# Writing out the loops over rounds and spans in a four-layer graph network

**Profiler page.** One profiled execution on the slowest core, in us unless ns is written; L12 is line 12 of the kernel. 1 busy time (PEld: TensorE's weight loads), 2 busy tenths in 40 slices (PEclk: granted clock), 3 DMA queues, 4 the chain that ended last, 5 costly groups with the idle time before them and its releaser, 6 DMA issues. The chain is left out here.

```text
span 1415.3 us, 25334 instructions
## 1 busy us (share of the span) xinstructions
PE 1128.2 (80%) x7716; PEld 791.6 (56%) x7716; DVE 924.8 (65%) x2891; ACT 531.3 (38%) x1234; POOL 542.8 (38%) x785
## 2 busy tenths in 40 slices
PE   8999999999999995899928663055966875886793
PEld 5565656566665653899926552044644654564561
DVE  3676868677676764126266777625777776776776
ACT  3444444444444441131304443762332332332331
POOL 2343333343343431002033666623543552552653
PEclk9999999999999995565658776556566566565555
DMA  4020201011010001100010000273433353344221
GB/s 133 1 65 1 64 0 64 18 46 50 15 64 0 20 1 58 32 0 0 0 71 30 30 0 0 49 283 125 105 95 117 87 113 118 87 84 147 53 62 45
DMA packets 53060, 82.56 MB, mean 58 GB/s; under 512 B 14903, under 2 KB 27591, under 8 KB 52455
## 3 DMA queue, kind: packets, MB, share of 16 engines
q1 hardware_dynamic: 50374, 80.43, 20.1%
q10 hardware_dynamic: 2592, 0.97, 0.3%
HBM read 58.24 MB, written 8.81 MB: 47 GB/s over the span
## 5 line engine op out<-in xcount | busy, mean ns | idle before, releaser
L294 POOL TENSOR_TENSOR zh<-z,h 128x512 f32<-128x512 f32 x64 | 95.2, 1488 | 245.0 <-ACT z L237 245.0
L1619 PE MATMUL ps<-x_near,wh 128*32 128x64 f32 x2048 | 78.0, 296 | 57.4 <-DVE x_near L1504 54.7
L375 DVE SCALAR_TENSOR_TENSOR n_pre<-ps,b_hh,r 128x512 f32<-128x512 f32 x80 | 59.6, 745 | 83.9 <-ACT r L235 83.3
L1415 ACT ACTIVATE ps<-ps,bias 128x64 f32<-128x64 f32 x128 | 37.1, 290 | 178.1 <-PE ps L1619 178.1
L235 ACT ACTIVATE r<-ps,b_rz 128x512 f32<-128x512 f32 x80 | 55.0, 687 | 118.4 <-PE ps L504 118.4
L385 DVE TENSOR_TENSOR n<-n,z 128x512 f32<-128x512 f32 x80 | 70.4, 880 | 43.9 <-ACT n L247 43.1
L1619 PEld LDWEIGHTS ps<-x_near,wh 128*32 128x32 f32 x2048 | 49.3, 149 | 87.6 <-DVE x_near L1504 80.2
L1454 POOL TENSOR_TENSOR x_near<-x_near,coefs 128x64 f32<-128x64 f32 x124 | 40.3, 325 | 143.5 <-DVE x_near L1536 73.1
L1470 POOL TENSOR_TENSOR sums<-sums,far 128x256 f32<-128x256 f32 (+7 forms) x116 | 88.0, 759 | 17.2 <-DVE sums L1562 17.2
L237 ACT ACTIVATE z<-ps,b_rz 128x512 f32<-128x512 f32 x80 | 55.0, 688 | 82.2 <-PE ps L508 82.2
L504 PE MATMUL ps<-agg_sb,w_both 128*128 128x512 f32 x160 | 83.0, 600 | 0.0
(11 more groups left out here) (216 smaller groups left out, 2773.8 us busy)
## 6 DMA issues: line engine op xcount, KB each, us to landing
coefs<-near_coefs SPq DMA_DIRECT2D x16, 320.0 KB, 7.1
coefs<-near_coefs SPq DMA_DIRECT2D x16, 288.0 KB, 7.3
h_in<-in_x_fm SPq DMA_DIRECT2D x16, 256.0 KB
x_rows<-in_x_nm SPq DMA_DIRECT2D x16, 256.0 KB
adj<-in_adj_nm SPq DMA_DIRECT2D x16, 256.0 KB, 8.9
X<-in_x_nm SPq DMA_DIRECT2D x8, 512.0 KB, 4.3
x_in<-X SPq DMA_DIRECT2D x16, 256.0 KB, 2.4
staged<-X SPq DMA_DIRECT2D x8, 512.0 KB, 3.4
```

The source lines that it names most:

```text
L294: nc.gpsimd.tensor_tensor(zh[:, s, :], z[:, s, :], src[:, s, :], ALU.mult).then_inc(zh_ready, 1)
L375: nc.vector.scalar_tensor_tensor(out=n_pre[:, s, :], in0=ps[:, HN[s], :], scalar=b_hh[:, 2:3], in1=r[:, s, :], op0=ALU.add, op1=ALU.mult). ...
L1619: one = nc.tensor.matmul(ps[rows, bank, column], wh[:, which, rows], moving, start=False, stop=True, skip_group_check=True)
```

**Timings so far.**

| what | value |
|---|---|
| median of 3 runs | 1416.15 us (1415.11 to 1417.57) |
| profiled execution | 1417.21 us, span 1415.3 us |
| instructions in the trace | 25334 |
| TensorE busy (PE) | 1128.2 us, 80% |
| VectorE busy (DVE) | 924.8 us, 65% |
| ScalarE, GpSimd busy | 531.3 us, 542.8 us (38% each) |
| mean granted TensorE clock | 0.752 |

**Task.**

```python
x = layernorm(x + L0(x))   # 5 rounds: aggregate over edges, then a GRU cell
x = layernorm(x + L1(x))   # two graph convolutions on five groups of joints (25 nodes), fused by a softmax
x = layernorm(x + L2(x))   # graph attention: masked softmax, h' = att @ (h W), layer norm, gelu
x = layernorm(x + L3(x))   # a scan over the 128 nodes, one after another:

def step(h, i):            # L3; norm_adjT = adj^T / degree
    x_par = einsum('bj,bjd->bd', norm_adjT[:, i], h)      # sees the nodes already rewritten
    r, z = sigmoid(split(x_i @ W_ioux.T + b_ioux + x_par @ W_iouh.T + b_iouh))
    hc = tanh(x_i @ W_coux.T + b_coux + x_par * r @ W_couh.T + b_couh)
    h[:, i] = z * x_par + (1 - z) * hc
```

**Modification.** In the group convolution, the attention, the end of the attention and the scan, the hardware loops of all engines become loops of the program that writes the kernel, so that every round and every span has instructions of its own and all counts and addresses are constants. The order of the work on each engine stays. The first layer's loop over pairs of tiles stays a hardware loop. SyncE's part of the scan was already written out. The same edit is made in 19 places; these are the ones of the scan, and one of each other kind:

```diff
# group convolution, attention, end of attention (sync, scalar, gpsimd, vector, tensor)
-            with dve.Fori(0, ROUNDS) as it:
+            for it in range(0, ROUNDS):
...
-            with act.Fori(1, ROUNDS) as it:
+            for it in range(1, ROUNDS):
                 normalise(it)
                 lay(it - 1)
...
# scan
-            with act.Fori(0, P // SPAN) as span:
+            for span in range(0, P // SPAN):
...
-            with pool.Fori(0, P // SPAN) as span:
+            for span in range(0, P // SPAN):
...
-            with dve.Fori(0, P // SPAN) as span:
+            for span in range(0, P // SPAN):
...
-            with pe.Fori(0, P // SPAN) as span:
+            for span in range(0, P // SPAN):
```

More of the change, by code:

```diff
@@ L619, in _ @@
             sp.dma_start(dram["inverse_n"], node_degree[:]).then_inc(inverse_stored, 16)
-            with sp.Fori(0, ROUNDS) as it:
+            for it in range(0, ROUNDS):
                 for s in range(SLOTS):
@@ L636, in _ @@
             act.wait_ge(fuse_ready, 1)
-            with act.Fori(0, ROUNDS) as it:
+            for it in range(0, ROUNDS):
                 for s in range(SLOTS):
@@ L663, in _ @@
             nc.gpsimd.memset(ones_q[:], 1.0).then_inc(ones_set, 1)
-            with pool.Fori(0, ROUNDS) as it:
+            for it in range(0, ROUNDS):
                 for s in range(SLOTS):
@@ L761, in _ @@
             pe.wait_ge(w_in, 32)
-            with pe.Fori(0, ROUNDS) as it:
+            for it in range(0, ROUNDS):
                 for s in range(SLOTS):
```

**Effect.** Faster: a run takes 1.3% less time than it did.

The changed kernel takes 1396.45 us (median of 4 runs, 1396.14 to 1400.73) against 1415.89 us before (4 runs, 1415.11 to 1417.57): a ratio of 0.9868, 95% interval 0.9847 to 0.9889, 19.4 us less. The profiled execution of the changed kernel is its slowest of the four, 1400.73 us with a span of 1398.9 us, so that its trace has 16.4 us of the gain. The edit stands in 20 places of the source, one more than was counted ahead of the prediction.

The account below looks back on a forecast made before the run. The prediction took the loop-turn cost on the engine others wait for, VectorE at the scan's turns, as what can be won: 12.4 us there plus 1 to 2 us elsewhere, giving 1402 us, range 1394 to 1411 us.

Parts of the forecast that it names:

- The pauses: Scan's three turns: VectorE's unexplained idle time before a span's first copy, TensorE waiting; about 3.9, 4.8, 3.7 us, 12.4 us together.
- the branch and the fetch of the loop's first instructions: VectorE at the scan's turns: what the prediction took its unnamed gap for, 4.41 us at the first turn.
- The attention's turn: Attention stage: VectorE goes from one round to the next at 778 us without any gap, so the loops give little.
- Register arithmetic and the smaller turns: Waits' counts and the smaller turns: mostly done while engines stand waiting, so an estimated gain of 1 to 2 us.
- The feared pauses inside the spans: Rival: fetching longer straight code pauses each of four spans 4.5 us, 18 us, time 1422 us; slower by over 0.2%: 0.06.

**Why the prediction was right, and where its sum was short.**

**The main cause.** VectorE's way back to the start of its loop over the scan's spans stopped it for 4.4 to 4.8 us at each of three turns, with TensorE and the first node of the span waiting behind it. With this one loop written out and all others kept, the kernel took 1397.15 us; with all written out and this one kept, 1416.7 us, which is the time of the kernel before (ratio 1.0008, 0.9983 to 1.0032). The whole change took 1396.45 us.

**The pauses: right, and their sum right partly by luck.** The prediction took, at each turn, the smaller of VectorE's unexplained idle time and TensorE's wait for it: 3.9, 4.8 and 3.7 us, 12.4 us in all. From TensorE's first base product to the transposes that had waited, the three turns lost 3.97, 4.13 and 4.16 us, 12.3 us. TensorE's waits of 3.94, 6.23 and 3.71 us went away whole, but its work ahead of the transposes did not keep its length. At the middle turn it took 3.55 us at a granted clock of 1.00 before and 5.65 us at 0.58 after, so that TensorE itself now set the start, and 4.13 us were won where the prediction had 4.83; at the third turn it was 0.45 us shorter (5.76 and 5.31 us). The two misses nearly cancel. This work at the middle turn, before and after (stretch, length, busy times with their counts, TensorE's granted clock, DMA share, GB/s):

```profile
1179.30:1182.85 3.55, 3.55 (x100) 2.92 (x100) 3.12 (x12) 0.59 (x1) 2.90 (x5) 1.00 0.60 201
```

```profile
1177.54:1183.19 5.65, 5.65 (x100) 4.51 (x100) 4.84 (x15) 0.58 (x1) 2.67 (x5) 0.58 0.74 260
```

**What stops VectorE: the way back, and with it a fetch.** The prediction named the branch and the fetch of the loop's first instructions. With a loop of two turns and two spans in each, only the span that begins with a way back has the pause (4.33 us), and the one inside the body, with the same register arithmetic, has none. The traces' DMA packets bear the fetch out. In the kernel before and in the runs that kept the loop there are ten pauses, of 3.76 to 4.83 us. In each, one packet of 8 KB on an instruction queue (q14) starts 1.65 to 2.77 us after VectorE's last operation, and VectorE's copy begins 1.70 to 1.81 us after that packet has landed. So the pauses differ by when the packet comes. At the eight turns without a way back, no packet moves on that queue from 1 us before the normalisation's end to 3 us after the copy's start. The record doesn't name the engine that a packet is for; this is told from the times alone. The queues with their packets, MB and share, in VectorE's pause before (1072.54 to 1076.95 us) and from the same place after (1073.61 to 1077.50 us):

```profile
q1 hardware_dynamic: 1067, 1.47, 99.3%
q8 instruction: 1, 0.02, 1.4%
q14 instruction: 1, 0.01, 0.4%
```

```profile
q1 hardware_dynamic: 1039, 1.40, 99.3%
```

The Trainium skill, page "Runtime: NRT & Kernel Launch", section "Instruction fetch mechanics", says that a taken branch to code outside the engine's small window of instructions stalls it until the target has been fetched, and that straight code is fetched ahead. The traces here agree on both sides: 4.33 us at the way back, none in the straight part.

**The attention's turn: right.** The prediction expected nothing there, since VectorE goes from round to round without a gap. With all loops but VectorE's scan loop written out, nothing was won that can be measured. In the kernel before, no packet moves on any instruction queue from 777 to 924.9 us, a stretch with two more turns of the attention, at which VectorE has no gap either. A round of the attention has 76 instructions that move data on VectorE, a span of the scan 347; no run here changed a body's size alone, so that size is the reason is not shown. The rule that the Trainium skill states on the page "Runtime: NRT & Kernel Launch", in "Instruction fetch mechanics", would give this difference if the attention's body is short enough for its start to be still in the window. The trace of the kernel before agrees, with no gap at the way back at 777.94 us.

**Register arithmetic and the smaller turns: counted 1 to 2 us, none shown.** With all of these gone but VectorE's own in the scan, the ratio to the kernel before is 1.0008, and its interval (0.9983 to 1.0032) still allows a gain of 2.4 us. VectorE's own could show in the nodes of the four spans: they took 355.9 us before and 355.0 us after, and this 0.9 us is less than the 2.2 us by which one span differs from another. So 1 to 2 us are neither found nor excluded. TensorE's own pause at a turn, 2.6 to 2.95 us, and the table loads that ScalarE makes for its functions (15 before, 5 after, 1.28 us each) cost the turns nothing: with VectorE's loop alone written out both stay, and the three turns took 54.7 us, against 54.8 us with all written out. The store of the last block into `X`, 6.84 us, covers the pause.

**The missing term: TensorE after the wait, 4.7 us.** The sum stopped at the wait's end and took the work behind it as unchanged. In the kernel before this work ran at a granted clock of 0.50 to 0.65, right behind TensorE's idle time, and took 4.88, 5.75 and 5.74 us; in the changed kernel, without the idle time, it ran at 1.00 and took 3.90 us each. That the idle time alone lowers the clock is not shown: with products put into the idle time it was 1.00 only at the turn with 0.92 us of idle time left, but one stretch after 3.63 us of idle time ran at 1.00 as well. So the turns gave 16.7 us (12.3 and 4.7, less 0.2 us ahead of the base products), where the prediction had 12.4 (and 1 to 2 us for the rest), and the time came out 5.6 us below the 1402 us that were forecast. About 3 us of the measured 19.4 us are not in the profiled execution, which was the slowest of its four; where the other executions won it is not known.

**The feared pauses inside the spans did not come.** The rival in the prediction was that the longer straight program stops the engines for its fetch inside the spans too, 18 us in all. The nodes of the four spans took 355.0 us against 355.9 us before. Only those of the second span became slower, by 2.0 us, at a granted clock of 0.54 against 0.61.

**What to carry to other kernels.**

Look for idle time that the profile can't name right behind a loop's turn, on every engine, and ask which of these turns has another engine waiting behind it: here one of twenty loops held all of the gain, and writing out that one alone would have done. See whether a packet of an instruction queue moves in that idle time. A loop with few instructions in its body (76 that move data, against 347) showed no such pause, and a pause that ends before a transfer that all wait for costs nothing. Count also what the engine that was waiting does afterwards: a TensorE that has stood idle may do its next work at the lower clock, and the wait then costs more than its length.

**What was not expected of the hardware.**

- A way back cost VectorE 3.76 to 4.83 us in every turn of the scan that had one, and TensorE 2.45 to 2.95 us, with a packet of 16 KB on an instruction queue (q8) from within 0.1 us of TensorE's last operation. In the second span's turn of the kernel before, the DMA engines' share was 1.00 during most of VectorE's pause and 0.15 during TensorE's, as the table of stretches shows; whether transfers lengthen the pause was not tried.

```profile
1060.90:1063.50 2.60, 0.01 (x1) 0.00 (x0) 2.53 (x10) 2.52 (x4) 0.00 (x0) 0.50 0.15 17
...
1073.70:1077.69 3.99, 0.05 (x4) 0.00 (x0) 0.74 (x2) 1.87 (x2) 0.00 (x0) 1.00 1.00 362
```

- Writing loops out also took away ten ScalarE table loads of 1283 ns, 12.8 us of its busy time: in the hardware loops the loads stand in every turn. Here that was worth nothing that can be measured.
